# One exp per key tile instead of one per pair of key tiles in an attention kernel

## What was changed

The one PSUM tensor for scores becomes two of 1,024 columns, one for even and one for odd key tiles. Each key tile gets an exp of its own, and each of the two tensors its own gate: TensorE waits, before it writes one, for the exp that last read this one. The count of exps doubles, so the waits of the multiplication with V go by key tile.

```diff
     pk = kt % 2
     E = c.Earea[ui % 2]
-    S.wait(nc.tensor, "expd", c.scps_gate)
+    S.wait(nc.tensor, "expd", c.scps_gate[pk])
     for (no, nw) in chunks(c.TH):
         last = nc.tensor.matmul(
-            c.scps[:, pk * c.TH + no: pk * c.TH + no + nw],
+            c.scps[pk][:, no:no + nw],
             c.KT[kv % 2][:, kt * 128:(kt + 1) * 128],
             c.qth[parh][:, th * c.TH + no: th * c.TH + no + nw],
             start=True, stop=True)
     v2 = S.inc(last, "scmm")
-    if kt % 2 == 1:
-        S.wait(nc.scalar, "scmm", v2)
-        c.scps_gate = S.inc(
-            nc.scalar.activation(E[:, (kt - 1) * c.TH:(kt + 1) * c.TH],
-                                 c.scps, AF.Exp, scale=SCALE), "expd")
+    S.wait(nc.scalar, "scmm", v2)
+    c.scps_gate[pk] = S.inc(
+        nc.scalar.activation(E[:, kt * c.TH:(kt + 1) * c.TH],
+                             c.scps[pk], AF.Exp, scale=SCALE), "expd")
...
-            S.wait(nc.tensor, "expd", c.expd_end[ui] - 15 + kt // 2)
+            S.wait(nc.tensor, "expd", c.expd_end[ui] - 31 + kt)
...
-            scps = _a(nc.psum_tensor("scps", [128, 2 * TH], F32)).ap()
+            scps = [_a(nc.psum_tensor(f"scps{i}", [128, TH], F32)).ap()
+                    for i in range(2)]
...
-            c.scps_gate = 0
+            c.scps_gate = [0, 0]
```

## What the kernel has to compute

```python
x = x + layernorm(attn(layernorm(x)))
x = x + layernorm(ffn(layernorm(x)))

# attn: 32 heads, 8 KV heads, head size 128, x of 2 x 8192 x 4096
q = rope((x @ Wq.T) split into heads)
K, V = k_cache[block_table], v_cache[block_table]   # 8 x 4096 x 128, each used by 4 heads
scores = q @ K.T / sqrt(128)
ctx = softmax(scores) @ V
return ctx @ Wo.T

# ffn
base = x @ W0.T + b0
return base + 2 * sum_l(dropout_l((x @ A_l.T) @ B_l.T))   # 4 of rank 16
```

## Baseline

| what | value |
|---|---|
| median of 3 timed runs | 8548.89 us (8275.28 to 8626.29) |
| the profiled execution | 8228.25 us |
| its span, slowest core (core 6) | 8226.7 us |
| TensorE matmul (PE) busy | 5288.6 us, 64% of the span |
| ScalarE (ACT) busy | 1958.7 us, 24% |
| VectorE (DVE) busy | 1943.9 us, 24% |
| chain of waits, share of the span: exp, line 100 | 22% |
| chain of waits, share of the span: scores, line 91 | 13% |

### Its profile

One profiled execution on the slowest core, in us unless ns is written; L12 is line 12 of the kernel. 1 busy time (PEld: TensorE's weight loads), 2 busy tenths in 40 slices (PEclk: granted clock), 3 DMA queues, 4 the chain that ended last, 5 costly groups with the idle time before them and its releaser, 6 DMA issues.

```text
span 8226.7 us, 90297 instructions; the slowest of 8 cores (8170.7 to 8226.7 us)
## 1 busy us (share of the span) xinstructions
PE 5288.6 (64%) x35776; PEld 2843.8 (35%) x35776; DVE 1943.9 (24%) x3126; ACT 1958.7 (24%) x1169; POOL 98.3 (1%) x166
## 2 busy tenths in 40 slices
PE   2799976566565656565656658989511488899600
PEld 1344433344343434343434423434211233333200
DVE  7333320100101010101010000000266433333344
ACT  0000005555555555555555500000000000000000
POOL 0000000000000000000000000000000000000000
PEclk9899989999999999999999979999755699899855
DMA  4222220000000000000000042232344322322365
GB/s 153 64 60 54 62 51 6 14 16 11 21 9 21 11 19 11 21 11 19 11 14 9 11 121 71 55 71 54 101 179 163 125 68 69 84 70 71 96 230 225
DMA packets 147475, 520.74 MB, mean 63 GB/s; under 512 B 17136, under 2 KB 66816, under 8 KB 120192
## 3 DMA queue, kind: packets, MB, share of 16 engines
q1 hardware_dynamic: 125136, 362.90, 12.3%
q0 software_dynamic: 19632, 118.51, 7.9%
q10 hardware_dynamic: 2304, 33.56, 1.1%
HBM read 465.62 MB, written 167.77 MB: 77 GB/s over the span
## 4 chain that ended last, share of the span: by engine, by line
PE 40%; ACT 22%; DVE 15%; DMA 14%; issue 5%; SPq 2%; DVEq 1%; ACTq 0%; POOL 0%; PEldq 0%; POOLq 0%
ACT BIGT L100 22%; PE scps L91 13%; PE qps L367 11%; PE wpso L562 10%; DMA mtb<-m 5%; DVE stats L283 4%; DMA SS<-x 3%; DVE accb L593 3%; DMA BIGT<-x2sp 3%; DMA wslo<-wo 2%; PE wpsf L562 2%; SPq L550 1%; DVE xnb L296 1%; DVE ostf L603 1%; PE cxb L114 1%
## 5 line engine op out<-in xcount | busy, mean ns | idle before, releaser
L100 ACT ACTIVATE BIGT<-scps 128x2048 bf16<-128x2048 f32 x1024 | 1922.0, 1877 | 2578.3 <-PE scps L91 2578.3
L91 PE MATMUL scps<-qth,KT 128*128 128x512 bf16 x4096 | 1103.9, 393 | 1115.2 <-ACT BIGT L100 1108.8
L114 PE MATMUL cxb<-SS,BIGT 128*128 128x129 bf16 x16384 | 1170.0, 224 | 0.4
L114 PEld LDWEIGHTS cxb<-SS,BIGT 128*128 128x128 bf16 x16384 | 1069.7, 99 | 273.0 <-issue 28.4
L562 PE MATMUL wpso<-wslo,BIGT 128*128 128x512 bf16 x4096 | 926.1, 390 | 202.5 <-DMA wslo<-wo 119.3
L562 PE MATMUL wpsf<-SS,BIGT 128*128 128x512 bf16 x4096 | 965.8, 396 | 126.5 <-DMA SS<-w 126.5
L367 PE MATMUL qps<-BIGT,wqs 128*128 128x512 bf16 x4096 | 887.1, 380 | 18.6 <-DMA wqs<-wq 18.6
L91 PEld LDWEIGHTS scps<-qth,KT 128*128 128x128 bf16 x4096 | 337.3, 98 | 1537.0 <-issue 1319.1
L289 ACT ACTIVATE rstd<-aggr,epsb 128x1 f32<-128x1 f32 x64 | 18.8, 294 | 3478.0 <-DVE aggr L286 3478.0
L128 DVE RECIPROCAL recb<-cxb 128x1 f32<-128x1 f32 x512 | 86.2, 168 | 2964.7 <-PE cxb L114 2908.2
L562 PEld LDWEIGHTS wpso<-wslo,BIGT 128*128 128x128 bf16 x4096 | 406.4, 100 | 721.9 <-issue 262.8
(11 more groups left out here) (54 smaller groups left out, 1678.8 us busy)
## 6 DMA issues: line engine op xcount, KB each, us to landing
SS<-x SPq DMA_DIRECT2D x32, 2048.0 KB, 12.7
wqs<-wq POOLq DMA_DIRECT2D x32, 1024.0 KB, 7.9
wslo<-wo POOLq DMA_DIRECT2D x32, 1024.0 KB, 19.9
attnsp<-osto SPq DMA_DIRECT2D x128, 256.0 KB, 2.0
SS<-attnsp SPq DMA_DIRECT2D x16, 2048.0 KB, 9.4
x2sp<-x2b SPq DMA_DIRECT2D x16, 2048.0 KB, 7.2
SS<-w POOLq DMA_DIRECT2D x32, 1024.0 KB, 17.5
ffnsp<-ostf SPq DMA_DIRECT2D x128, 256.0 KB, 2.1
```

The lines of the kernel that those rows point to most:

```text
L91: last = nc.tensor.matmul(c.scps[:, pk * c.TH + no: pk * c.TH + no + nw], c.KT[kv % 2][:, kt * 128:(kt + 1) * 128], c.qth[parh][:, th * c. ...
L100: nc.scalar.activation(E[:, (kt - 1) * c.TH:(kt + 1) * c.TH], c.scps, AF.Exp, scale=SCALE), "expd")
L114: last = nc.tensor.matmul(c.cxb[bk][:, slot * 129:slot * 129 + 129], E[:, kt * c.TH + tc * 128: kt * c.TH + (tc + 1) * 128], c.vp[(kv % 2) ...
```

## Forecast, written ahead of the run

Bounds: TensorE's and ScalarE's own work, nearly equal, and a loop through both, taken as 2.3 us a pair; 960 x 0.84 = about 800 us off 8228 gives about 7430 profiled, named 7500 us timed, range 7300 to 7780.

## On the chip

The kernel now needs 12.1% less time.

The kernel after the change took 7538.94 us in the median of ten timed runs (7244.19 to 7723.95), against 8549.62 us before (8249.33 to 8669.03, ten runs). The ratio is 0.8788, with a 95% interval of 0.8703 to 0.8873.

A forecast was written before the change was run, and what follows sets the result against it.

The forecast's parts named there:

- the forecast had allowed 70 us: Whole kernel: earlier timed runs lay 0.6 to 4.8% above the profiled execution, so about 7430 us was named as 7500.
- some 4.5 us per two pairs: Attention: loop left by TensorE's order, of score tile, V, score tile, two exps, two handovers; 4.5 us per two pairs.
- I take 2.3 us a pair, 0.84 us less than before: Attention, pair of key tiles: 2.3 us instead of 3.14 us; 960 x 0.84 gives about 800 us gained.
- 1.02 + 1.08 = 2.10 us a pair: Attention: TensorE's own work as a remaining bound, scores 1.02 us plus V matmuls 1.08 us a pair.
- Two exps were put at 2.17 us: Attention: ScalarE's own work as a remaining bound, two exps of 1,024 columns a pair, 2.17 us.
- about 1.09 us: Attention: one exp of 1,024 columns, on a straight line between 294 ns (one element) and 1,877 ns (2,048 columns).
- The turn of a unit: Attention, change of unit: ScalarE idles 4.31 us there, set by TensorE and VectorE; claimed to gain nothing.
- 15 full pairs of 16: Attention: 15 of 16 pairs in each of 64 units gain, 960 pairs x 0.84 us, about 800 us.
- The risk, a slower clock for a TensorE without gaps: Attention: at half clock 2.1 us a pair become 4.2, some 9250 us; chance of slower by over 2%: 0.02.

## Afterwards

### Why the prediction was right, and which term was too small

**The main cause.** Before, scores and exp took turns: one PSUM area for a pair of key tiles, one exp for both, one wait each way. After, TensorE writes one tile while ScalarE reads the other. A pair fell from 3.14 to 2.06 us and attention from 3537 to 2534 us on core 0, 1003 us, against 974 us of the span. Neither half brings this alone: with early exps but a common wait of TensorE for both, the pair took 2.77 us and attention 3165 us; with separate waits but both exps held until both tiles were written, also 2.77 us, and 3179 us; with the exp cut in two and nothing else, 3.20 us and 3615 us. Measured from that last one, each half alone takes 0.43 us off the pair (450 and 436 us of attention) and both together 1.14 us (1081 us): with either half alone ScalarE still waits 0.83 us in every pair; with both it waits 0.32 us in two pairs.

The Trainium skill's page "Perfetto Trace Analysis" (Matmuls) advises that independent groups of matmuls rotate through PSUM banks, so that the evacuation of one overlaps the next group's matmuls; the runs agree (3.14 us a pair became 2.06), and add that the 2.77 us of the half changes is what one gets when the banks rotate but one wait still spans both.

**The forecast.** It gave 7430 us for the profiled execution and 7500 us (7300 to 7780) for the median; measured were 7253.87 and 7538.94 us. Direction and mechanism held: no work removed, the turn-taking ended, and a loop over two pairs (second tile, V, first tile, two exps, two handovers) left as the bound. With eight V matmuls after each score tile, which breaks the loop, the pair fell further to 1.86 us, where ScalarE has no gap. That the median lies within 40 us of 7500 is luck: the gain came out 176 us larger than forecast, and the median lies 285 us above the profiled execution, where the forecast had allowed 70 us; the two errors nearly cancel.

**The term that was mis-sized: the loop of "some 4.5 us per two pairs", from which (half of it, rounded up) "I take 2.3 us a pair, 0.84 us less than before" came.** The loop took 4.11 us, so the pair 2.06 us, 1.08 less; 960 x 0.24 us are 230 us of too small a gain. From start to start one round is 0.43 us to the V matmuls, 0.91 to the next first tile, 0.69 to its exp, 0.92 to the second exp, 1.03 for it, 0.14 back. The score tiles and the two handovers were right: together they are the 1.26 us that ScalarE waited for scores in a pair before, and 0.43 + 0.69 + 0.14 = 1.26 us after. The error is in V and in the exps:
- V was put at its record of 1.08 us and took 0.91 from start to start: records of one group overlap those of the next. For the same reason "1.02 + 1.08 = 2.10 us a pair" was too much for TensorE's own work: by the starts, scores take 0.86 us (before: scores at 3001.02, V at 3001.88) and V 0.91, 1.77 us in all. Before, the V matmuls were followed by a wait, but their spacing could be worked out there too: (1.08 - 0.22) / 15 = 0.057 us, with 224 ns as the mean of one record on the page, and 0.91 us for 16.
- Two exps were put at 2.17 us and took 0.92 + 1.03 = 1.95. Of the 0.22 us, 0.13 come from the price of one, "about 1.09 us" by a straight line from a one-element activation, against a record of 1.02; the rest is that a second exp starts 0.92 us after the first. The two measured sizes give (1877 - 1021) / 1024 = 0.84 ns a column and about 165 ns besides; the one-element activation, at 294 ns, takes a bias from memory and is not on that line.

The Trainium skill's page "ScalarE: Activation LUTs" (What ACT_TABLE_LOAD costs) states 186 ns plus 0.833 ns a column for an activation without a pointer operand, 93 ns more with one, and an overlap of about 93 ns between successive ones. That makes 1039 and 1892 ns for the two sizes; the trace has 1021 and 1877, and 1021 - 923 = 98 ns of overlap, so it agrees within 2% on the durations. By that page an estimate of ScalarE's share of a pair is 2 x (1039 - 93) ns = 1.89 us; measured was 1.86 us a pair where exps followed each other without a gap.

**The turn of a unit "gains nothing".** Nearly so. From the start of the last pair's exp to that of the next unit's first it was 6.19 us and is 5.64 us (as a median over the turns of core 0, 5.88 and 5.70); in it TensorE waits 1.93 and 0.68 us for VectorE at its transposes, as before. But the two pairs behind the turn last 2.50 and 2.54 us, not 2.06 (medians 2.59 and 2.46). TensorE's timeline of the kernel after shows them:

```profile
2982.82 1.02 PE L91 MATMUL scps<-qth,KT 128*128 128x512 bf16 x4
2983.68 1.73 PE L113 MATMUL cxb<-SS,BIGT 128*128 128x129 bf16 x16
2985.32 1.02 PE L91 MATMUL scps<-qth,KT 128*128 128x512 bf16 x4
2986.18 1.78 PE L113 MATMUL cxb<-SS,BIGT 128*128 128x129 bf16 x16
2987.87 1.02 PE L91 MATMUL scps<-qth,KT 128*128 128x512 bf16 x4
2988.73 1.07 PE L113 MATMUL cxb<-SS,BIGT 128*128 128x129 bf16 x16
```

There 16 V matmuls take 1.64 and 1.69 us instead of 0.91, at a granted clock of 1.00 (2979 to 2990 us). These are the 32 matmuls of the unit's first 128 tokens, each of which waits for its own exp's semaphore; the waits are the only difference in the code, but that they are the cause was not tried. Before, the exp covered most of it (the two pairs took 3.14 and 3.42 us). Over these three steps 12.75 us became 10.68, 2.07 us less, while three steady pairs gain 3.25. The prediction's count of 15 full pairs of 16 was a fair sum for a different split: 960 x 1.08 us are 1037 us, against 1003 measured on core 0.

**The risk, a slower clock for a TensorE without gaps.** It did not come with the change: TensorE was busy 2116 of 2534 us of attention and the granted clock of the stage was 0.95, as before, so that the feared doubling of TensorE's work to 4.2 us a pair did not occur.

### What to carry to other kernels

Where two engines hand one buffer back and forth, write down for each direction what releases what: cutting the producer's wait or the consumer's wait alone left the consumer waiting 0.83 us in every pair here, both together 0.32 us in two pairs. Price an overlapped stage by the distance between starts of successive groups, not by the length of their records, and look at the order of the in-order queue for a loop that spans two rounds: it can hold the pace (2.06 us) above that of the busiest engine (1.86 us).

### What the runs showed of the hardware that was not expected

- Consecutive exps overlap: a record of 1.02 us, but one exp every 0.92 to 0.94 us. A single exp of 2,048 columns (1.88 us) therefore costs only 0.06 us less than two of 1,024 (1.94 us).
- In the first unit, which has no V matmuls, TensorE's granted clock rose with the change as well. Kernel before, windows view of core 0:

```profile
1200.00:1240.00 40.00, 18.82 (x42) 4.36 (x40) 0.00 (x0) 18.77 (x10) 1.88 (x2) 0.50 0.21 39
```

Kernel after:

```profile
1200.00:1240.00 40.00, 29.06 (x148) 10.05 (x147) 0.00 (x0) 37.78 (x41) 1.83 (x2) 0.97 0.22 40
```

Before, the granted clock was 0.50, the lower of the two levels (1.2 GHz), with TensorE idle about half of the time, and a pair took 3.98 us. After, it was 0.97, almost all at the upper level (2.4 GHz), and a pair took 1.86 us: the exps alone. In 16 pairs that is 34 us. In the three runs with one half of the change or neither, it stayed at 0.50.
